# The order of VectorE's, GpSimd's and the store queue's work in the last three token tiles of an attention and feed-forward block

## The diff under test

On VectorE, in the iterations 61, 62 and 63, y's lower part and the division come ahead of v of the next tile, and the residual sum of tile n - 3 comes behind v (in iteration 63 behind the projection's residual) instead of at the end of the iteration before. The statistics of tile 61 move from iteration 62, ahead of the last masks, to iteration 63, ahead of the last division. On GpSimd, in iteration 62, the last part of the numerators' operand comes ahead of tile 61's norm. The store queue issues the stores of tiles 58 to 61 one iteration later, behind the next transposing DMA.

```diff
@@ vector
                     if n == 1:
                         ffn_sum(0, 2)
+                    if tail(n - 1):
+
+                        t_y(n - 1)
+                        if n == NT - 1:
+                            ln2(n - 2)
+                        values(n)
                     ahead(chunks(n)[0])
-                    if tail(n - 1):
-                        t_y(n - 1)
                     if n:
                         ahead(chunks(n)[1])
-                    values(n)
+                    if tail(n - 1):
+                        if n < NT - 1:
+                            ffn(n - 3)
+                    else:
+                        values(n)
@@
                 if 1 <= n < NT:
                     proj(n - 1)
                 if n == NT - 1:
+                    ffn(n - 3)
                     t_y(n)
-                if 1 <= n < NT:
+                if 1 <= n < NT and n != NT - 2:
                     ln2(n - 1)
@@
-                elif 2 <= n < NT - 1:
+                elif 2 <= n < NT - 4:
                     ffn(n - 2)
@@ gpsimd
+                elif n == NT - 2:
+
+                    spread(n + 1)
+                    proj(n - 1)
                 elif n >= 1:
                     proj(n - 1)
-                if n + 1 < NT:
+                if n + 1 < NT - 1:
                     spread(n + 1)
@@ sync
                 elif n >= 2:
-                    m = n - 2
-                    sp.wait_ge(s_res, m + 1)
-                    e.dma_start(out_d[m * P:(m + 1) * P, :], xs[:, m % NX, :]).then_inc(s_out[m % NX], 16)
+
+                    first = n - 2 if n <= NT - 4 else n - 3
+                    end = n - 1 if n < NT - 4 or n == NT else n - 2
+                    for m in range(first, end):
+                        sp.wait_ge(s_res, m + 1)
+                        e.dma_start(out_d[m * P:(m + 1) * P, :], xs[:, m % NX, :]).then_inc(s_out[m % NX], 16)
```

More of the change, by code:

```diff
@@ L990, in _ @@
                         ffn_sum(0, 2)
-                    ahead(chunks(n)[0])
                     if tail(n - 1):
                         t_y(n - 1)
+                        if n == NT - 1:
+                            ln2(n - 2)
+                        values(n)
+                    ahead(chunks(n)[0])
                     if n:
                         ahead(chunks(n)[1])
-                    values(n)
+                    if tail(n - 1):
[3 more added lines that the diff above has]
+                        values(n)
                     if n == 0:
```

## The program it belongs to

```python
def step(carry, inp):                       # 16 heads of 32, over 1024 tokens, 8 sequences
    kv = kv + kt[..., :, None] * vt[..., None, :]
    ksum = ksum + kt
    num = jnp.einsum('bhi,bhij->bhj', qt, kv)
    den = jnp.einsum('bhi,bhi->bh', qt, ksum)[..., None] + EPS
    return ((kv, ksum), num / den)
# attention: qkv = x @ W_attn + b_attn; q = elu(q) + 1; k = elu(k) + 1; y @ W_proj + b_proj
# ffn: quantize_e4m3(x) @ quantize_e4m3(weight).T + bias
x = L0_attn_x                               # (8, 1024, 512) float32
x = x + _L0_attn_ref(_layernorm(x), ...)
x = x + _L0_ffn_ref(_layernorm(x), ...)
```

## Where the time went without the edit

| what | value |
|---|---|
| median of 3 runs | 950.37 us |
| the profiled execution: time, span | 948.85 us, 947.1 us |
| PE busy | 918.2 us, 97% of the span |
| DVE, ACT, POOL busy | 731.8, 745.6, 641.3 us |
| chain that ended last, whole span | PE 90% |
| from 904 us on: longest waits of PE | 1.2 us for ACT yt, 1.1 us for DVE yt |
| tile 61: statistics on DVE, first start to last end | 926.06 to 927.22 us |
| tile 61: root and norm on POOL | 927.30 to 928.72 us |
| tile 61: two casts on ACT (x, x2b) | 929.41 to 930.70 us |
| tile 61: y on DVE, three steps | 913.31 to 914.48 us |

### Profiler output for the unedited kernel

The page is one execution under the profiler, slowest core; times in us unless marked ns, Lnnn a source line. Parts: engine busy times, 40 slices in busy tenths (PEclk is TensorE's granted clock), DMA queues, the critical chain, the costliest instruction groups (busy, mean ns, idle before and its releaser), DMA issues.

```text
span 947.1 us, 44776 instructions
## 1 busy us (share of the span) xinstructions
PE 918.2 (97%) x19470; PEld 490.5 (52%) x19532; DVE 731.8 (77%) x1404; ACT 745.6 (79%) x1358; POOL 641.3 (68%) x713
## 2 busy tenths in 40 slices
PE   5998999999999999999999999999999999999896
PEld 2455555555555555555555555555555555555454
DVE  6999879787777777778687687777778687676687
ACT  5788787877869688787877868788787878868874
POOL 5659877766767677676776667677676676764433
PEclk9999999999999999999999999999999999999999
DMA  8926564565464554565555465555555455462421
GB/s 268 143 41 109 109 119 103 97 119 97 95 122 100 98 116 104 96 114 105 95 114 107 91 116 106 89 118 108 92 114 112 89 114 110 90 103 59 76 69 59
DMA packets 252036, 99.12 MB, mean 105 GB/s; under 512 B 232384, under 2 KB 232640, under 8 KB 251840
## 3 DMA queue, kind: packets, MB, share of 16 engines
q1 hardware_dynamic: 251840, 96.25, 52.3%
HBM read 22.81 MB, written 16.78 MB: 42 GB/s over the span
## 4 chain that ended last, share of the span: by engine, by line
PE 90%; POOL 3%; issue 2%; ACT 2%; DVE 2%; SPq 1%; DMA 1%; ACTq 0%; POOLq 0%
PE R L235 77%; PE S L235 13%; POOL st L1029 1%; POOL xn L1031 1%; DMA x2t<-x2b 0%; ACT raw L477 0%; POOL xs L1076 0%; PE R L239 0%; DVE raw L739 0%; POOL raw L1062 0%; DMA xs<-in_L_attn_x 0%; ACT ktok L477 0%; SPq L1227 0%; DVE v L728 0%; ACT o L477 0%
## 5 line engine op out<-in xcount | busy, mean ns | idle before, releaser
L235 PE MATMUL R<-xt,wh 128*128 128x512 f16 x1024 | 306.2, 381 | 2.4 <-ACT wh L477 2.4
L716 DVE SCALAR_TENSOR_TENSOR qk<-qk,rel 128x512 f32<-128x512 f32 x128 | 112.8, 884 | 118.1 <-ACT rel L489 118.1
L477 ACT ACTIVATE raw<-qk 64x512 f32<-64x512 f32 x256 | 160.8, 628 | 48.9 <-PE S L235 45.7
L235 PE MATMUL R<-xt,wl 128*128 128x512 f16 x512 | 194.0, 380 | 0.0
L1083 POOL TENSOR_TENSOR yhl<-y,yhl 128x512 f16<-128x512 f32 x60 | 70.0, 1167 | 146.1 <-ACT yhl L477 146.1
L235 PE MATMUL R<-wh,xt 128*128 128x512 f16 x512 | 158.0, 379 | 0.0
L235 PEld LDWEIGHTS R<-xt,wh 128*128 128x128 f16 x1024 | 96.7, 98 | 116.0 <-DVE xt L882 2.6
L739 DVE TENSOR_TENSOR raw<-S,causal 64x1024 f32<-64x1024 f32 x128 | 155.9, 1218 | 0.9
L1029 POOL TENSOR_TENSOR st<-st,half 128x1 f32<-128x1 f32 x127 | 92.7, 730 | 90.6 <-DVE st L705 89.8
L235 PE MATMUL R<-wph,yt 128*128 128x512 f16 (+1 forms) x520 | 132.4, 377 | 3.9 <-ACT yt L477 1.9
L486 ACT ACTIVATE qk<-R,bqk,wm 128x512 f32<-128x512 f32 x128 | 98.9, 773 | 35.6 <-PE R L235 35.0
(11 more groups left out here) (108 smaller groups left out, 1364.8 us busy)
## 6 DMA issues: line engine op xcount, KB each, us to landing
xs<-in_L_attn_x SPq DMA_DIRECT2D x64, 256.0 KB, 3.1
out<-xs SPq DMA_DIRECT2D x63, 256.0 KB, 2.4
raw<-in_L_attn_W_attn SPq DMA_DIRECT2D x3, 1024.0 KB, 9.5
xs<-in_L_attn_W_proj SPq DMA_DIRECT2D x4, 256.0 KB
raw<-in_L_ffn_weight SPq DMA_DIRECT2D x1, 1024.0 KB, 17.0
raw<-raw SPq DMA_TRANSPOSE x63, 3.7
x2t<-x2b SPq DMA_TRANSPOSE x62, 2.5
xt<-xnhl SPq DMA_TRANSPOSE x60, 3.5
```

The source lines that it names most:

```text
L235: return e.matmul(out, a, b, start=start, stop=stop, skip_group_check=True)
L477: return e.activation(out, in_, ACT.Copy, **more)
L716: e.scalar_tensor_tensor(qk[j % 2][:, i, :], qk[j % 2][:, i, :], 1.0, rel[:, (u - 1) % 2, :], ALU.min, ALU.add).then_inc(s_phi, 1)
```

## On the chip

The kernel needs nearly the same time, 0.25% less.

The changed kernel took 948.78 us (median of 11 runs, 946.89 to 950.04), beside 951.12 us for the kernel before on the same chip: ratio 0.9975, 95% interval 0.9964 to 0.9987. A second comparison of the same two kernels gave 949.22 us beside 950.58 us: 0.9983, interval 0.9973 to 0.9992. The change makes the kernel faster by about 0.2%, 1.4 to 2.3 us.

What follows compares the result with a forecast made beforehand. The prediction took TensorE, busy 97% of the span, to carry the run, with ScalarE setting the pace late in the last three tiles. Its sum was 950.37 - 1.05 = 949.3 us, range 948.1 to 950.5.

Steps and rivals of the forecast that it cites:

- The step that said why the wait goes: Tail, TensorE at 913.45 us: y's lower part, made first VectorE work after the masks, ends near 910.6; the 1.12 us wait vanishes.
- the first term: State product of tile 62: v ends at 913.3, so it starts near 913.4 instead of 914.42; 1.0 of 1.12 us kept.
- ScalarE's chain moves up as a whole: ScalarE from yt of tile 61 (920.05) to yt of tile 62 (928.30): works without a gap, moves up by the same 1.0 us.
- Statistics and GpSimd's order taken as neutral: Tile 61's statistics fit between tile 62's lower part and the last numerators; states ahead of GpSimd's norm were not late; no size.
- The end chain: The end of the run: this chain was claimed to keep its length, with no gain or loss.
- The way to the other side: Before the last yt: tile 61's statistics, norm, casts end near 932.5, slack about 0.5 us; 3 us later gives 951.4 us.

## Review

### Why the prediction was nearly right, and what it had wrong

The forecast was 949.3 us, 1.05 us below the time before, with a range of 948.1 to 950.5. Measured were 948.78 us (range held) and, in a second comparison, 949.22 us; the gain was larger than forecast: ratios 0.9975 (0.9964 to 0.9987) and 0.9983 (0.9973 to 0.9992), 2.3 and 1.4 us as differences of medians, and 1.5 us in the traces. The traces are compared over the tail, from the start of ScalarE's yt of tile 60 (the high part of the transposed y) to the end: 37.80 us before, 36.31 and 36.27 us after. The sum of the forecast takes off 1.05 us, while the one term that it names is 1.0.

**The main cause.** VectorE no longer stands idle for 1.31 us, and then works 0.70 us, on the residual sum of tile 58 in front of y's lower part and v, which TensorE needs. The sum needs ScalarE's output o, which comes only after ScalarE's yt. In the kernel before:

```profile
909.79 0.59 ACT L477 ACTIVATE o<-R 128x512 f16<-128x512 f32 x1
```

```profile
910.42 0.70 DVE L844 TENSOR_TENSOR xs<-o,xs 128x512 f32<-128x512 f16 x1 [1.31 <-ACT o L477]
```

```profile
914.42 0.76 PE L235 MATMUL R<-v,ktok 64*32 64x33 f32 x64
```

Moved behind v, the sum holds nothing that TensorE waits for, as long as the stores are moved with it. This is 1.2 of the 1.5 us. Two runs show that it, and not the order of y and v, is the gain. With v put back ahead of y but the sums left late, TensorE's state product of tile 62 began 3.83 us into the tail (3.94 with the change, 5.12 before), and the kernel took 948.71 us beside 950.18 us, ratio 0.9989 (0.9976 to 1.0002). That interval just includes no gain; what decides is the trace. With y put ahead of v but the sums left where they were, it began at 5.17 us, and the kernel took 950.17 us beside 950.18 us, ratio 1.0005 (0.9994 to 1.0016): TensorE's wait of 1.12 us for y's lower part became one of 1.28 us for v.

**The step that said why the wait goes.** The prediction named the residual sum and v together as what stood ahead of the lower part and gave the credit to the lower part being first. The wait did vanish, but for the other reason. The row with 1.31 us idle ahead of that sum stood in the trace of the kernel before, and the prediction did not ask what each of the two moves would do alone. Its forecast of the start of the state product came out near, 4.1 us into the tail for the measured 3.94, but the number does not speak for the reason given: with the other order of y and v the start was 3.83.

**The size of the first term.** 1.0 us was forecast to be kept of the 1.12 us, since v would follow y. The state product of tile 62, which comes next, started 1.18 us earlier (5.12 - 3.94). The limit was named rightly: TensorE went on as soon as v was done (913.93, start at 914.03). But lower part and division together took 1.74 us from ScalarE's yt to the start of v (910.69 to 912.43), where the forecast had 1.85 (909.90 to 911.75), as each step starts a little ahead of the end written for the one before (910.72 + 0.69 against 911.33).

**ScalarE's chain moves up as a whole.** Right: the forecast passed the gain on through ScalarE, which works without a gap from yt of tile 61 to yt of tile 62, and the latter came 1.20 us earlier (19.00 to 17.80 us into the tail).

**Statistics and GpSimd's order taken as neutral.** Not quite, by one trace of each case. With the statistics of tile 61 back ahead of the last masks, and GpSimd's norm back ahead of the last states, ScalarE's copies of the state waited 0.28 us for VectorE's state sum, yt of tile 62 came at 18.08 us, and the tail was 36.88 us. So this half guards 0.28 us of the gain; the rest of the longer tail, 0.28 us behind yt of tile 62, is not shown to be its own. Done alone in the kernel before, the same move made the last yt wait 0.70 us for the casts of tile 61, and the tail was 0.43 us longer (38.23 us). In front of a chain that has moved up it helps, in front of one that has not it hurts.

**The end chain keeps its length.** From the last yt to the end it did: 12.98 us before, 12.96 us after. Between yt of tile 62 and the last yt the change gained a further 0.27 us that was not forecast (5.82 to 5.55 us). That part is not shown to be an effect of the change: the gap of TensorE ahead of the last transposes varied from run to run with the same instructions.

**The way to the other side.** Tile 61's statistics, norm and casts move late, and the forecast left them 0.5 us of slack before they would hold the last yt. That was too hopeful: in the first trace the casts ended at 933.53 us and yt started 0.83 us after the transposes instead of 0.66, 0.17 us lost; in the second nothing was lost, but no slack was left either. The price named for this way, 951.4 us if the casts end 3 us later, does not follow from that slack either: 3 less 0.5 on top of 949.3 is 951.8 us.

**What was left out of the sum.** The move of the stores was not priced at all. The gain depends on it: with it undone and all else kept, the kernel took 958.51 us in one run and the tail 44.34 us. The queue takes its work in order: the sum of tile 58 ended at 917.02 us, its store went out at 917.05 and the transposing DMA behind it at 917.48, 5.02 us into the tail instead of 2.43. TensorE waited 3.38 us for that transpose of x2, and 2.48 us for the next. The chances are also worth a word: faster by over 0.2% had 0.20, and the first comparison lies there (0.25%), the second just inside the band of 0.2%, which had 0.73 (0.17%).

After those waits TensorE worked at its lower level: the granted clock was 1.00 from 915 to 920 us, 0.60 from 920 to 924 us and 0.50 from 936 to 940 us, and matmuls of 512 columns started 0.43 us apart (922.71, 923.14) where they start 0.22 us apart at the full clock (924.32, 924.54). That is the 1.2 GHz level against 2.4 GHz. The Trainium skill, TensorE: Matmul & The Clock Gate, section "What's actually happening", says that a gate lets clock pulses through by how busy the array has been of late, with 1.2 GHz as the idle state. The Trainium skill, TensorE: Matmul & The Clock Gate, section "Wait — 56ns, not 53.3ns?", gives 426.7 and 215.7 ns between the starts of matmuls of 512 columns at the two levels; the trace agrees, with 0.43 and 0.22 us, and in it the low level comes after the two waits.

Against the changed kernel, the 8.03 us divide like this. Late inputs: 3.28 us up to the start of tile 59's feed-forward product (5.69 to 8.97 us into the tail), and 0.84 us from tile 61's transposes to the start of tile 60's product (7.56 to 8.40 us); the second wait adds less than its 2.48 us, because TensorE has a gap of 1.38 us in that stretch of the changed kernel, which is missing here. The stretches in which TensorE worked at the low level: 1.38 us from tile 59's product to tile 61's transposes (3.24 to 4.62 us), 1.06 us from tile 60's product to yt of tile 62 (1.31 to 2.37 us) and 1.28 us from there to the last yt (5.55 to 6.83 us), where the clock was back at the full level for the last part. The last 0.19 us lie behind it. So 4.1 us are the late transposing DMAs themselves, and nearly half of the loss, 3.7 us, falls in the stretches with the low clock; no run takes the clock's share apart from the rest of them.

### What to carry to other kernels

When an engine takes its work in order, look for the operation whose input comes last and that nobody on the path waits for, and move that one back; here two useful operations that changed places behind it gained nothing. Every such move must be followed to who waits for its result: here the store queue waited for the moved sum, and with its stores left in place the tail was 8 us longer, for a gain of 1.5. A part of a change that pays off in a chain that has moved up can be a loss without it, as the statistics' move was, so price parts in the schedule that the other parts leave.

### What the runs showed of the hardware

TensorE's instruction stream is the same in all these kernels, and yet the time between the start of the last four projection matmuls of tile 62 and the start of the next transposes was 0.92, 1.05, 1.18, 1.33, 1.36, 1.52 and 1.61 us in seven traces (in this order: the changed kernel twice; only the statistics moved; the statistics put back; the kernel before; only y ahead of v; v put back ahead of y), and 0.86 us in the eighth, with the stores put back. Where the timeline marks a gap there, of 0.15 to 0.58 us, it puts it down to "issue", with no releaser. In the trace with v ahead of y it was 0.58 us although y had been ready since 930.59:

```profile
929.90 0.69 DVE L775 TENSOR_TENSOR y<-S,den 128x512 f32<-128x512 f32 x1
```

```profile
930.17 1.03 PE L235 MATMUL R<-wph,yt 128*128 128x512 f16 x4
931.78 0.63 PE L239 MATMUL R<-ident,y 128*128 128x128 f32 x4 [0.58 <-issue]
```

A gap of the same kind stood in tile 61's projection, 0.56 us long before and 1.38 us after, where ScalarE set the pace. In the changed kernel it used up nearly all the room there: the transposes of y of tile 62 ended at 927.82 us and ScalarE was free for them at 927.87. The DMA's instruction fetches do not settle it: with v put back ahead of y one of 8 KB ran at 931.6 us, within the gap of 0.58 us, but in the kernel before none moved between 932 and 934.2 us, where a gap of 0.33 us stands. What makes these gaps stays open; differences of 0.3 to 0.5 us behind yt 62 are therefore not read as effects of the edits. Traces of the same code also reach the start of the tail at different times, 908.63 to 912.46 us, which is why the tails and not the spans are compared.
